# Expert norm and transposes inside the last part of cross-attention, and the first expert's units ahead of the last router products, in a decoder layer

**Profiler page.** How to read it: one execution, slowest core, us unless ns; L and a number is a source line. 1 busy time by engine, 2 the same in 40 slices (tenths; PEclk the granted TensorE clock), 3 DMA queues, 4 the chain that set the end, 5 groups by cost and what they waited for, 6 DMA issues and landing times. The chain is left out here.

```text
span 976.3 us, 22463 instructions
## 1 busy us (share of the span) xinstructions
PE 899.5 (92%) x8720; PEld 431.5 (44%) x8728; DVE 791.5 (81%) x1737; ACT 588.8 (60%) x684; POOL 180.4 (18%) x291
## 2 busy tenths in 40 slices
PE   4569999999699999999999999999999997999998
PEld 2235555555123333232333332333333326888887
DVE  7747777776789999999999999999999905655555
ACT  4314554445047778888878888888887895322221
POOL 2446564546300000000000000000000004200000
PEclk9789999999569999999999999999999995999999
DMA  6734777877672423233333333232324000000000
GB/s 175 236 103 153 249 239 242 240 234 225 144 273 42 84 42 72 54 69 57 70 56 65 62 59 67 53 73 55 71 48 78 2 2 0 1 12 1 11 11 11
DMA packets 60281, 91.37 MB, mean 94 GB/s; under 512 B 8864, under 2 KB 45216, under 8 KB 59800
## 3 DMA queue, kind: packets, MB, share of 16 engines
q1 hardware_dynamic: 60184, 90.04, 35.9%
HBM read 50.46 MB, written 37.98 MB: 91 GB/s over the span
## 5 line engine op out<-in xcount | busy, mean ns | idle before, releaser
L1407 ACT ACTIVATE x_probs<-S 128x1024 f32<-128x1024 f32 (+1 forms) x416 | 423.8, 1025 | 130.5 <-PE S L1316 117.6
L1447 DVE TENSOR_REDUCE x_pmax<-ring 128x1 f32<-128x512 f32 x768 | 475.5, 679 | 11.4 <-PE ring L1256 7.2
L1287 PE MATMUL U<-x_probs,x_v 128*9 128x256 f32 (+1 forms) x3328 | 259.3, 384 | 8.5 <-ACT x_u L1398 8.1
L1316 PE MATMUL S<-x_q,x_k 54*128 54x256 bf16 (+1 forms) x1664 | 251.4, 279 | 0.0
L1256 PE MATMUL ring<-x_k,x_q 51*128 51x512 bf16 x768 | 228.7, 395 | 12.0 <-DVE x_pmax L1447 9.4
L1316 PEld LDWEIGHTS S<-x_q,x_k 54*128 54x128 bf16 (+1 forms) x1664 | 86.7, 95 | 161.2 <-issue 85.3
L1256 PEld LDWEIGHTS ring<-x_k,x_q 51*128 51x128 bf16 x768 | 71.8, 95 | 84.2 <-DVE x_pmax L1447 74.4
L960 ACT ACTIVATE s_probs<-S 128x1024 f32<-128x1024 f32 x64 | 51.7, 811 | 80.3 <-PE S L890 79.3
L1287 PEld LDWEIGHTS U<-x_probs,x_v 128*9 128x9 f32 (+1 forms) x3328 | 50.2, 88 | 112.6 <-issue 67.2
L1678 ACT ACTIVATE e_silu<-S 128x512 f32<-128x512 f32 x64 | 38.3, 598 | 101.0 <-PE S L1613 99.6
L1421 POOL TENSOR_TENSOR x_mparts<-x_nmax,x_zero 128x8 bf16<-128x8 f32 x32 | 6.4, 201 | 485.9 <-DVE x_nmax L1457 485.9
(11 more groups left out here) (186 smaller groups left out, 923.0 us busy)
## 6 DMA issues: line engine op xcount, KB each, us to landing
scr_ks<-c_k SPq DMA_DIRECT2D x48, 400.2 KB, 7.3
x_k<-scr_ks SPq DMA_DIRECT2D x64, 300.2 KB
scr_v<-c_v SPq DMA_DIRECT2D x8, 936.0 KB, 8.9
x_v<-scr_v SPq DMA_DIRECT2D x32, 234.0 KB, 4.8
c_ctx<-in_ctxT SPq DMA_DIRECT2D x8, 800.5 KB, 6.0
e_wd<-scr_ks_self SPq DMA_DIRECT2D x8, 384.0 KB, 4.5
scr_qs<-xn SPq DMA_DIRECT2D x48, 64.0 KB, 2.9
x_q<-scr_qs SPq DMA_DIRECT2D x64, 48.0 KB
```

What stands on the lines that cost most here:

```text
L1287: mm = pe.matmul(U[32 * t:32 * t + VW, 0:T], vv[g][0:m, kt, t, :], probs[0:m, (g * KT + kt) % 4, par, j * T:(j + 1) * T], start=(kt == 0), ...
L1316: return pe.matmul(S[0:m, u % 2, par, j * T:(j + 1) * T], kb[g][rows, j, kt * P:kt * P + m], qb[g][rows, j, :], start=True, stop=True)
L1407: act.activation(probs[0:m, u % 4, :, :], S[0:m, u % 2, :, :], ACT.Exp)\
L1447: dve.tensor_reduce(pmax[i][:, par, TT * j + qt, c:c + 1], ring[r][:], AX.X, ALU.max).then_inc(drained, 1)
```

**Starting point.**

| | before |
|---|---|
| median of 3 runs | 978.47 us (977.98 to 982.64) |
| profiled execution, its time / its span | 978.08 / 976.3 us |
| PE busy | 899.5 us (92%) |
| DVE / ACT / POOL busy | 791.5 / 588.8 / 180.4 us |
| last unit of cross-attention to the barrier (805.0 to 809.4): PE busy, granted clock | 1.59 of 4.40 us, 0.89 |
| barrier to first transpose (809.4 to 812.7): PE busy, clock | 0.00 of 3.30 us, 0.50 |
| transposes and router logits (812.7 to 823.5): PE busy, clock | 10.60 of 10.80 us, 0.50 |
| first expert's units (823.5 to 828.0): PE busy, clock | 4.50 of 4.50 us, 0.50 |
| two later expert steps of 4.5 us (834.4 to 843.5): clock | 1.00 |

**Reference program.**

```python
x = x + self_attn(layernorm(x))                       # x: 8 x 256 x 128, 16 heads, causal
x = x + cross_attn(layernorm(x), ctx, ctx, weights)   # ctx: 8 x 1601 x 128
x = x + ffn(layernorm(x))

def ffn(xf):                                          # xf: 2048 x 128
    scores = softmax(xf @ gate_w.T)                   # 8 experts
    w, idx = top_k(scores, 2)
    w = w / (w.sum(-1) + 1e-20)                       # scattered into cw: 2048 x 8
    h = silu(xf @ w_gate[e]) * (xf @ w_up[e])         # for each expert e, 256 wide
    return sum_e cw[:, e] * (h @ w_down[e])
```

**Patch.** Early tiles (the first 14 of 16, of batches 0 to 6) get their root from GpSimd and are normalised by VectorE within the third group of the last batch. Three chunks of four tiles are transposed by TensorE as three new ring jobs of the last group, and copied to `xnT` by VectorE. The expert stage begins with the logits of these three chunks, then the first hidden unit, the transposes of the last chunk, the second unit and the last chunk's logits. Rounding and splitting of `x` and of the weights are spread over the first expert steps (`AHEAD` 2 for 3), and VectorE does the first two hidden products before the router chain, the next two within it. In self-attention's start, SyncE issues the loads of batch 1 and of `wo` ahead of the maxima rows.

```diff
@@ norm
+def norm_tiles(dve, nm, x, xn, tiles):
+    for t in tiles:
+        dve.tensor_scalar(xn[:, t, :], x[:, t, :], nm.mv[:, t, 0:1], nm.rs[:, t, 1:2],
+                          ALU.subtract, ALU.mult).then_inc(nm.ready, 1)
+
+def norm_pool_root(pool, nm, tiles):
+    o = slice(tiles[0], tiles[-1] + 1)
+    pool.wait_ge(nm.stats, 1 + tiles[-1] + 1)
+    pool.tensor_tensor(nm.rs[:, o, 0], nm.mv[:, o, 1], nm.offset[:, o], ALU.add).then_inc(nm.shifted, 1)
+    pool.wait_ge(nm.shifted, 1)
+    pool.tensor_tensor(nm.rs[:, o, 1], nm.rs[:, o, 0], nm.power[:, o], ALU.pow).then_inc(nm.rooted, 1)
@@ self_attention_stage, SyncE
                 store_parts(sp, operands, N // 2, 1, stacks.stored, [(2, None, 0), (1, None, 0)])
-                maxima_rows(SA, 0)
+                sp.dma_start(wo[:], io["swo"]).then_inc(wo_in, 16)
                 load_self_operands(sp, scr, stacks, 1, 1)
                 load_values(1, 1)
-                sp.dma_start(wo[:], io["swo"]).then_inc(wo_in, 16)
+                maxima_rows(SA, 0)
@@ cross_ring
+TURNS = [(3, 0), (3, 5), (3, 8)]
+    if last and (g, kt) in TURNS:
+        jobs.append(("normed", TURNS.index((g, kt))))
@@ cross_attention_stage, TensorE
+                                elif kind == "normed":
+                                    pe.wait_ge(next_norm.ready, CT * (a + 1))
+                                    pe.wait_ge(drained, use + k - 2)
+                                    for n in range(CT):
+                                        mm = pe.transpose(ring[r][:, n * P:(n + 1) * P],
+                                                          xn[:, CT * a + n, :], ident[:])
+                                    mm.then_inc(filled, 1)
@@ ScalarE
                 evacuate(G - 1, B * UNITS, NG - 2)
-                norm_scalar_root(act, next_norm, EARLY_TILES)
@@ GpSimd
                 with pool.Fori(2, NG) as group:
                     split(group)
+                norm_pool_root(pool, next_norm, EARLY_TILES)
@@ VectorE
+                                elif kind == "normed":
+                                    dve.wait_ge(filled, use + k + 1)
+                                    dve.tensor_copy(xnT[:, a * CK:(a + 1) * CK], ring[r][:])\
+                                       .then_inc(drained, 1)
...
+                            if last and (g, kt) == (2, 6):
+                                dve.wait_ge(next_norm.rooted, 1)
+                                dve.wait_ge(stacks.stored[0], 16 * NPROD * B)
+                                norm_tiles(dve, next_norm, x, xn, EARLY_TILES)
@@ expert_stage
-        AHEAD = 3
+        AHEAD = 2
@@ TensorE
-                norm_tensor(pe, nm, xn, ident, banks[5:7], 0)
-                for c in range(NC):
-                    if c + 1 < NC:
-                        norm_tensor(pe, nm, xn, ident, banks[5:7], c + 1)
-                    pe.wait_ge(nm.out, c + 1)
...
+                for c in range(NC - 1):
+                    logits_of(c)
                 pe.wait_ge(x_second, 1)
+                hidden_units(0, 0, True)
+                pe.wait_ge(nm.ready, NT)
+                for n in range(CT):
+                    mm = pe.transpose(banks[6][:, n * P:(n + 1) * P], xn[:, NT - CT + n, :], ident[:])
+                mm.then_inc(nm.turned, 1)
+                hidden_units(0, 1, True)
+                pe.wait_ge(nm.out, 1)
+                logits_of(NC - 1).then_inc(logits, 1)
                 piece(0, True)
@@ ScalarE
                 norm_scalar_root(act, nm, LAST_TILES)
                 act.wait_ge(w_in, 16 * 5)
-                for c in range(NC):
-                    if c < AHEAD:
-                        split_weights(c)
-                    act.wait_ge(nm.turned, c + 1)
-                    act.copy(x_p[0][:, c * CK:(c + 1) * CK], banks[5 + c % 2]).then_inc(x_first, 1)
-                    norm_scalar_out(act, nm, banks[5:7], xnT, c)
-                act.wait_ge(shifted, 1)
-                act.activation(r["p"][:], r["p"][:], ACT.Exp).then_inc(exped, 1)
+                split_weights(0)
+                round_x(0)
+                split_weights(1)
                 def piece(c, first):
                     for k in range(HU):
+                        if first and k == 1:
+                            act.wait_ge(nm.turned, 1)
+                            act.copy(xnT[:, (NC - 1) * CK:], banks[6]).then_inc(nm.out, 1)
+                        if first and k == 2:
+                            act.wait_ge(shifted, 1)
+                            act.activation(r["p"][:], r["p"][:], ACT.Exp).then_inc(exped, 1)
@@ VectorE
                 norm_aggregate(dve, nm, LAST_TILES)
-                norm_vector(dve, nm, x, xn, 2)
+                dve.wait_ge(nm.rooted, 2)
+                dve.reciprocal(nm.rs[:, NT - TT:, 1], nm.rs[:, NT - TT:, 0]).then_inc(nm.rooted, 1)
+                dve.wait_ge(nm.rooted, 3)
+                norm_tiles(dve, nm, x, xn, LAST_TILES)
...
+                for k in range(FT):
+                    hidden_unit(0, k, True)
+                dve.wait_ge(logits, 1)
                 then(dve.tensor_copy(r["logit"][:], banks[7][:, 0:NT * E].rearrange("p (t e) -> p t e", e=E)))
...
                     if left == "p":
-                        for k in range(FT):
+                        for k in range(FT, 2 * FT):
                             hidden_unit(0, k, True)
```

More of the change, by code:

```diff
@@ L308, in __init__ @@
         self.eps = ctx.enter_context(nc.sbuf_tensor(tag + "eps", [P, 1], F32))
-        self.counted, self.stats, self.rooted, self.ready, self.turned, self.out = sems(
-            nc, ctx, " ".join(tag + n for n in "counted_s stats_s rooted_s ready_s turned_s out_s".split()))
+        self.offset, self.power = (ctx.enter_context(nc.sbuf_tensor(tag + n, [P, NT], F32))
+                                   for n in ("offset", "power"))
+        self.counted, self.stats, self.rooted, self.ready, self.turned, self.out, self.shifted = sems(
+            nc, ctx, " ".join(tag + n for n in "counted_s stats_s rooted_s ready_s turned_s out_s "
+                                               "shifted_s".split()))
 def norm_stats(dve, nm, x, b):
@@ L1150, in over_batches, with cross_attention_stage @@
         batch(b, b == 0, b == B - 1)
-def cross_attention_stage(nc, io, scr, ring, S4, U, x, stacks, ident, identb, context, queries,
+def cross_attention_stage(nc, io, scr, ring, S4, U, x, xn, xnT, stacks, ident, identb, context, queries,
                           next_norm, experts):
@@ L1429, in split @@
                         .then_inc(msplit, 1)
-                pool.memset(zero[:], 0.0).then_inc(set_up, 1)
+                for tile, value in ((zero, 0.0), (next_norm.offset, EPS), (next_norm.power, -0.5)):
+                    pool.memset(tile[:], value).then_inc(set_up, 1)
                 queries.pool_root(pool, B - 1)
@@ L1434, in _ @@
                 queries.pool_bias(pool, x, B - 1)
-                pool.wait_ge(set_up, 1)
+                pool.wait_ge(set_up, 3)
                 split(0)
@@ L1597, in _, with logits_of @@
             def _(pe):
-                norm_tensor(pe, nm, xn, ident, banks[5:7], 0)
-                for c in range(NC):
-                    if c + 1 < NC:
-                        norm_tensor(pe, nm, xn, ident, banks[5:7], c + 1)
-                    pe.wait_ge(nm.out, c + 1)
-                    if c == 0:
-                        pe.wait_ge(w_in, 16 * 5)
+                def logits_of(c):
                     for t in range(CT * c, CT * (c + 1)):
@@ L1607, in _ @@
                                        start=True, stop=True, skip_group_check=True)
-                mm.then_inc(logits, 1)
+                    return mm
+                pe.wait_ge(w_in, 16 * 5)
                 def product(out, stationary, moving):
@@ L1642, in piece @@
                         for f in range(FT):
-                            hidden_units(c, FT * e + f, first)
+                            if not (first and e == 0):
+                                hidden_units(c, FT * e + f, first)
                         if e > 0:
@@ L1660, in split_weights, with round_x @@
                         act.copy(parts[0][:, e, :], whole[:, e, :]).then_inc(w_first, 1)
+                def round_x(c):
+                    act.copy(x_p[0][:, c * CK:(c + 1) * CK], xnT[:, c * CK:(c + 1) * CK]).then_inc(x_first, 1)
                 norm_scalar_root(act, nm, LAST_TILES)
                 act.wait_ge(w_in, 16 * 5)
-                for c in range(NC):
-                    if c < AHEAD:
-                        split_weights(c)
-                    act.wait_ge(nm.turned, c + 1)
-                    act.copy(x_p[0][:, c * CK:(c + 1) * CK], banks[5 + c % 2]).then_inc(x_first, 1)
-                    norm_scalar_out(act, nm, banks[5:7], xnT, c)
-                act.wait_ge(shifted, 1)
-                act.activation(r["p"][:], r["p"][:], ACT.Exp).then_inc(exped, 1)
+                split_weights(0)
+                round_x(0)
+                split_weights(1)
```

(28 more changed lines are left out.)

**Forecast.** The prediction took each of the three changed places to lie where one engine waits. It summed -3.5 + 2.4 - 5.0 = -6.1 us to 972.2 us, and named 972.0 us likeliest, range 967.5 to 975.5.

**After the run.** New time over old: 0.9915, so faster.

| | before | after |
|---|---|---|
| median | 978.63 us (977.98 to 982.64, 5 runs) | 971.15 us (968.92 to 971.68, 5 runs) |
| ratio | | 0.9915, 95% interval 0.9892 to 0.9938 |
| profiled execution, its time / its span | 978.08 / 976.3 us | 968.92 / 967.1 us |
| self-attention, first scores to first copy of the sums (`s_u`) | 64.9 to 72.4 | 59.6 to 65.3 |
| last values product of self-attention starts | 241.9 | 235.1 |

What follows compares the result with a forecast made beforehand.

Steps and rivals of the forecast that it cites:

- All three places: Start of self-attention -3.5 us, end of cross-attention +2.4 us, transition to the experts -5.0 us.
- The sum's last step: Whole kernel: the three places' sum of -6.1 us was turned into a time of 972.2 us.
- the first gain: Start of self-attention: TensorE's wait for `wo` ends near 60.5 instead of 64.91, so it starts about 4 us earlier.
- I count 3.5: Start of self-attention: 3.5 us counted of about 4 us, since the stage may give some back.
- fitting into SyncE's idle time: Start of self-attention: loads and `wo` fit into SyncE's 5 us idle before the maxima rows, which still go at 56.53.
- Twelve were put at 2.4 us: End of cross-attention: two transposes took 0.44 us, so twelve added ones cost about 2.4 us.
- TensorE and ScalarE run at one pace there: End of cross-attention: ScalarE's exponentials and TensorE have next to no slack, so each added TensorE instruction costs time.
- The transition: From cross-attention to the experts: logits done at 822.6 instead of 823.5, one more expert done ahead; 5.0 us saved.
- That saves one expert step, 4.5 us, plus 0.5 for the chain: Transition: what started at 834.47 becomes the fourth expert, 4.5 us; router chain starts 1 us sooner, counted 0.5.

**Why the prediction was right, with errors that partly cancelled.**

The main cause of the 7.5 us is a small edit of the diff: in the start of self-attention SyncE now issues the weight `wo` and the loads of batch 1 ahead of the maxima rows. With this alone the kernel took 970.7 us against 978.1 (ratio 0.9925); with everything else and the old order it took 976.9 against 978.5 (ratio 0.9981). The parts that the change is named after bring 1.6 us together.

The forecast was 972.0 us, and 971.15 were measured, faster by over 0.5%, which had been given 0.68. All three places gained or cost with the sign forecast, but their sizes were off, so that the near hit of the total is in part luck. (The sum's last step is also off by 0.2: 978.47 - 6.1 is 972.4, not 972.2.)

**The place of the first gain was right, its size was half.** The prediction read from TensorE's wait, ended by the landing of `wo` at 64.9, that the start would come about 4 us sooner, and counted 3.5 since the stage may give some back. With the order alone the start came 5.3 us sooner, counted from the issue of the maxima rows, and 2.0 us came on top; of the two together, 7.3, next to nothing was given back (7.1 us were left at the end of the stage; 6.1 in the changed kernel's own profiled execution, where the clock was down ahead of the first scores). The 2.0 are the clock: TensorE had idled for 5.9 us before, after which the granted clock stood at 0.50 (1.2 GHz) for the next 6 us; with the wait gone it was 1.00 there, and the first batch's products up to the first sums took 5.5 us instead of 7.5. The mis-sized term is "I count 3.5": it took something off for losses and had no term for the clock behind a removed wait. The Trainium skill says ("DMA: Bandwidth & Descriptors", section "Anatomy of one DMA — SWDGE (gpsimd) path", which is on transfers that GpSimd issues) that a semaphore wait is made by the issuing sequencer before dispatch, not by the DMA engines. The trace of before agrees for SyncE: it issued nothing from 51.4 to 56.5, and `wo`, which needed nothing, went out at 60.9.

**The loads were rightly counted as fitting into SyncE's idle time.** With `wo` and the loads ahead, the maxima rows were still issued 0.25 us behind the copy that they wait for. With only `wo` moved, TensorE's first wait was as short, 0.6 us, but it waited 1.5 us for the loads of batch 1 at its row scores, and the kernel took 972.9 us. The prediction hadn't told the two apart.

**The transposes cost less than forecast.** Twelve were put at 2.4 us in cross-attention, by scaling two that took 0.44 us. Four took 0.66 us, so twelve 2.0, and 1.4 of it showed. From the last copy of the maxima rows to the statistics behind the barrier, kernels with the transposes took 26.1 us and those without 24.7 where the clock stayed up at the stage's end, and 26.6 and 25.2 where it fell there and the last four matmuls took 1.2 us instead of 0.7. Among the profiled executions before is of the first kind and the changed kernel of the second, so that between these two the stretch grew by 1.9. That TensorE and ScalarE run at one pace there, with next to no slack, was right in the main.

**The transition was mis-sized too.** The prediction had 5.0 us: one expert step of 4.5 us more ahead of the router chain's end, and 0.5 for an earlier chain. From the last statistics to the end it went from 166.9 to 163.5 us, 3.4 less. The sum, from the traces: the logits were copied 12.0 us after the statistics instead of 14.2 (2.2 gained, where the prediction had 1); the chain's last step started 10.7 us after that copy instead of 9.8 (0.9 lost); TensorE resumed 2.1 us after that last step instead of 1.1 (1.0 lost), as the first expert's four additions now stand ahead of the next product on VectorE. So TensorE resumed 24.8 us after the statistics instead of 25.0, with one expert more done (4.5 gained), and its first 12 matmuls took 4.4 us instead of 3.0 (1.4 lost), at a mean granted clock of 0.66 after 3.3 us of idle time. 0.3 + 4.5 - 1.4 gives the 3.4. The mis-sized term is "That saves one expert step, 4.5 us, plus 0.5 for the chain": it took the chain's length and TensorE's clock behind it as given, though the change moves GpSimd's splits and VectorE's additions into it.

**What lengthened the chain is shown.** With the splits of chunks 1 to 3 of x moved behind those of the weights on GpSimd, and nothing else, three steps of VectorE went from 0.95, 0.78 and 1.33 us to 0.29, 0.29 and 0.71, and one went from 0.39 to 0.80. The stretch from the logits' copy to the last step went from 10.7 to 9.3, and TensorE's wait from 3.3 to 2.0; that kernel took 968.2 us (ratio 0.9895 against the change's 0.9915). The long steps had ended 0.13 to 0.15 us behind GpSimd's instruction.

**By the traces the units' place isn't what gains.** With the first two hidden units behind the last logits again, it took 163.7 us from the statistics to the end against 163.5: the chain ends sooner, but with one expert less done ahead of it. The total was 972.0 us, ratio 0.9939, which does not exclude that the place is worth about 2 us. What then remains of the change in this stage, 3.2 of the 3.4 us, is the norm and transposes done in cross-attention together with the splits spread over the experts; these two were not run apart.

The forecast sum was -3.5 + 2.4 - 5.0 = -6.1. With the sizes that the traces showed it is -7.1 + 1.9 - 3.4 = -8.6, where the 1.9 hold 0.5 of lower clock that no transpose caused. So 3.6 us too little at self-attention were in part set off by 1.6 too much in the transition. Measured were 7.5, with an interval of 6.1 to 10.6. What stays open is 1 to 2 us: the parts alone add up to 9.0 us (7.4 and 1.6), and the whole measured 7.5; both lie in that interval, and 1.6 is itself known only to 0.9 to 2.7. Nor is it known what decides whether TensorE's clock falls at the end of cross-attention (0.5 us) and behind the wait ahead of the resumed experts (1.4 us); executions of kernels that differ little went either way.

**What to carry to other kernels.**

On a queue that issues in program order, ask of each transfer that needs nothing whether it stands behind one that waits: read the release of the first wait of each stage, and add to its length what the clock loses in the microseconds behind it (2.0 us on 5.3 here). Work moved off a critical chain onto another engine can come back as longer steps of that chain: look at what GpSimd does beside a chain of short VectorE steps with two inputs. When a change has several parts, price each by its own wait; the lines that look like housekeeping were worth over four times the rest. And when two traces differ over a stretch, look first whether the same matmuls took the same time in both: 0.5 us of what looked like the price of the transposes was the clock.

**What the runs showed of the hardware that was not expected.**

The clock after a wait wasn't ordered by the wait's length. In four kernels that differ little there, TensorE waited 3.34, 3.35, 2.63 and 1.98 us ahead of an expert's 12 matmuls, and these took 4.4, 3.1, 4.6 and 4.6 us, at a mean granted clock of 0.66, 1.00, 0.63 and 0.62. Of two waits of one length one was followed by the full clock and the other was not, and the shortest was followed by a lower clock too. A saving of a wait there is thus no sure saving of the clock.

VectorE's instruction with two inputs in SBUF was held for the whole rest of a GpSimd instruction, and once nearly for its whole length: it took 1.33 us, started at 823.91 beside one of GpSimd's that ran from 823.82 to 825.09. The same step took 0.29 us where GpSimd was idle, with the two units behind the last logits, and 0.72 in the kernel before, beside the end of a split of weights (831.39 to 832.17).
